# First attention of a two-layer transformer block: its order of work written in ticks, three search rounds, marks on VectorE

## What was changed

A group's work is placed by ticks: 72 ticks a group, a count of one tile on ScalarE in each. All 24 tiles are counted on ScalarE, in three rounds, each of two halves of 12 tiles; a half's `narrow` is spread over 6 or 8 ticks among other VectorE work, with semaphores in place of drains, and runs while the other half is counted. The ends of the search range are set at the first move (24 counts to either side) in place of being loaded. `mark` goes from GpSimd to VectorE. A group whose flag is raised first takes `count_again`, one more round on VectorE and the steps behind it, and `mark_slowly` only if the flag is still up.

```diff
-TURNS = 4
-SUB = 6
-CYCLE = TURNS * SUB
+TURN = 12
+CYCLE = 6 * TURN
...
+BEYOND = 24.0
+STEPS = (6, 8, 8)
+DAMPED = 0.9
+BEGIN, END = -27, CYCLE * (GROUPS - 1) + 224
...
+def due(now, begin, every=1, count=1):
+    return [(g, n) for g in range(GROUPS) for n in range(count) if CYCLE * g + begin + int(n * every) == now]
...
     @block.tensor
-                    pe.wait_ge(marked, TILES * g + 2 * NQ * (pair + 1))
...
+                for g, n in due(now, 152, 34, 2):
+                    weigh(2 * g + n)
+                for g, i in due(now, 119, 5.5, 12):
+                    turned_scores(g, i)
+                for g, tile in due(now, -27, 2.25, 4 * TB):
+                    scores(g, tile)
...
     @block.scalar
-                if tile == 0 and g + r:
-                    act.wait_ge(moved, 4 * g + r)
+                if tile % (TILES // 2) == 0:
+                    if k < 2:
+                        act.wait_ge(state_loaded[g % 2], 16 * (g // 2 + 1))
+                    if 6 * g + k >= 2:
+                        act.wait_ge(moved, 6 * g + k - 1)
...
+                for g, n in due(now, 0, 1, CYCLE):
+                    count(g, n // TURN, TILES // 2 * (n // TURN % 2) + n % TURN)
+                for g, i in due(now, 124, 5.5, 12):
+                    exps(g, i)
...
     @block.gpsimd
-            def mark(g, tile):
...
-                pool.tensor_scalar(drop[:, h, DROP_AT[t]:DROP_AT[t] + w], kept_scores(g, h, t), thr[:, col:col + 1],
-                                   None, ALU.is_lt).then_inc(marked, 1)
...
-                for tile in range(TILES):
-                    mark(g, tile)
...
     @block.vector
-                    if t and g >= 2:
-                        dve.wait_ge(marked, TILES * (g - 2) + 2 * (NQ * pair + t - 1) + side + 1)
...
+            def move(g, r, half, n):
+                now, end = state[g % 2], ends[g % 2]
+                mid, excess, slope = (now[:, c, half] for c in (MID, EXCESS, SLOPE))
+                low, high, w = end[:, 0:2, half], end[:, 2:4, half], half.stop - half.start
+                to, away = step[:, half], outside[:, half]
+                if n == 0:
+                    return dve.scalar_tensor_tensor(out=excess, in0=signs[:, half], scalar=-0.5, in1=half_width[:, half],
+                                                    op0=ALU.mult, op1=ALU.add)
+                if n == 1:
+                    dve.scalar_tensor_tensor(out=moves[:, :, half], in0=excess.unsqueeze(1).broadcast_to([P, 2, w]),
+                                             scalar=0.0, in1=upper[:, :, half], op0=ALU.is_gt, op1=ALU.is_equal)
+                    if r == 0:
+                        dve.memset(end[:, 1, half], BEYOND)
+                        dve.memset(end[:, 3, half], -BEYOND)
+                        dve.scalar_tensor_tensor(out=to, in0=excess, scalar=DAMPED, in1=slope, op0=ALU.mult, op1=ALU.mult)
+                    return dve.tensor_tensor(away, excess, excess, ALU.mult)
+                if n == 2:
+                    dve.tensor_scalar(away, away, NEAR, None, ALU.is_gt)
+                    if r == 0:
+                        return dve.tensor_tensor(to, to, mid, ALU.add)
+                if n == 3 and r == 0:
+                    dve.scalar_tensor_tensor(out=end[:, 0, half], in0=slope, scalar=-BEYOND, in1=to, op0=ALU.mult, op1=ALU.add)
+                    return dve.scalar_tensor_tensor(out=end[:, 2, half], in0=slope, scalar=BEYOND, in1=to,
+                                                    op0=ALU.mult, op1=ALU.add)
+                if n == (2 if r else 4):
+                    return dve.copy_predicated(end[:, :, half].rearrange("p (e z) c -> p e z c", e=2),
+                                               moves[:, :, half].bitcast(I32).unsqueeze(2).broadcast_to([P, 2, 2, w]),
+                                               now[:, MID:EXCESS + 1, half].unsqueeze(1).broadcast_to([P, 2, 2, w]))
+                if n == STEPS[r] - 1:
+                    return dve.copy_predicated(mid, away.bitcast(I32), to)
+                if n == 3:
+                    return dve.tensor_tensor(gap[:, :, half], high, low, ALU.subtract)
+                if n == 4:
+                    dve.reciprocal(share_of[:, half], gap[:, 1, half])
+                    return dve.tensor_tensor(to, end[:, 1, half], gap[:, 0, half], ALU.mult)
+                if n == 5:
+                    return dve.tensor_tensor(to, to, share_of[:, half], ALU.mult)
+                return dve.tensor_tensor(to, end[:, 0, half], to, ALU.subtract)
+            def narrow(g, k, n):
+                r, half = k // 2, slice(COLS // 2 * (k % 2), COLS // 2 * (k % 2 + 1))
+                before = 38 * g + (0, 5, 10, 17, 24, 31)[k]
+                if n == 0:
+                    dve.wait_ge(signed, 6 * g + k + 1)
+                    if before:
+                        dve.wait_ge(moved, 6 * g + k)
+                if before + n:
+                    dve.wait_ge(stepped, before + n)
+                if n < STEPS[r] - 1:
+                    move(g, r, half, n).then_inc(stepped, 1)
                 else:
+                    move(g, r, half, n).then_inc(moved, 1)
...
-            def count(g, t):
-                if t == 1:
-                    dve.wait_ge(state_loaded[g % 2], 16 * (g // 2 + 1))
...
+                if tile % (TILES // 2) == 0:
+                    dve.wait_ge(moved, 6 * g + 5 + tile // (TILES // 2))
...
+            def mark(g, tile):
+                h, t = tile_of(tile)
+                col, w = column(h, t), (t + 1) * P
+                if tile % (2 * NQ) == 0 and g >= 1:
+                    for side in range(2):
+                        dve.wait_ge(turned_ready[side], 12 * (g - 1) + 3 * (h // 2) + 3)
+                if tile == 0:
+                    dve.wait_ge(settled, 11 * g + 5)
+                dve.tensor_scalar(drop[:, h, DROP_AT[t]:DROP_AT[t] + w], kept_scores(g, h, t), thr[:, col:col + 1],
+                                  None, ALU.is_lt)
...
+            def count_again(g):
+                dve.tensor_scalar(state[g % 2][:, EXCESS, :], kept[:, :], -AIM, None, ALU.add)
+                dve.drain()
...
+                for tile in range(TILES):
...
+                    dve.tensor_tensor(below[:, 0, 0:w], kept_scores(g, h, t), above[:, 0, 0:w], ALU.subtract)
+                    dve.drain()
+                    dve.max(next8[:, col, :], below[:, 0, 0:w])
+                    dve.drain()
...
+                for tile in range(TILES):
+                    mark(g, tile)
...
+                    count_again(g)
...
+                    with dve.If(open_yet):
...
+            for now in range(BEGIN, END):
+                for k in range(6):
+                    for g, n in due(now, TURN * (k + 1), 1, STEPS[k // 2]):
+                        narrow(g, k, n)
+                for g, n in due(now, 106, 1, 11):
+                    threshold(g, n)
+                for g, n in due(now, 111, 1, 6):
+                    for tile in range(4 * n, 4 * n + 4):
+                        mark(g, tile)
+                for g, _ in due(now, 118):
+                    close_group(g)
+                for g, tile in due(now, 68, 1.5, TILES):
+                    last_count(g, tile)
+                for g, tile in due(now, 71, 1.5, TILES):
+                    next_eight(g, tile)
+                for g, tile in due(now, -26, 2.25, 4 * TB):
+                    row_max(g, tile)
...
```

More of the change, by code:

```diff
@@ L1504, in _ @@
             dve.memset(v_ones[:, :, :, :, HD:VW], 1.0)
-            dve.memset(guess[:, :, EXCESS, :], 0.0)
-            dve.memset(guess[:, :, HIGH + 1, :], 1.0 - AIM)
-            dve.tensor_reduce(in_head[:, :, :], ident[:, :].rearrange("p (z j d) -> p j z d", z=2, j=4), AX.X, ALU.add)
+            dve.tensor_reduce(in_head[:, :, :], ident[:, :].rearrange("p (z j d) -> p z j d", z=2, j=4), AX.X, ALU.add)
             for c in range(4):
@@ L1578, in make_guess @@
                 mean, var = (by_head(gb[g % 2][:, 32 * z + 32:32 * z + 32 + COLS]) for z in range(2))
-                mid, slope, low, high = (by_head(guess[:, g % 2, c, :]) for c in (MID, SLOPE, LOW, HIGH))
+                mid, slope = (by_head(guess[:, g % 2, c, :]) for c in (MID, SLOPE))
                 by_row = lambda c: select[:, :, c].unsqueeze(1).broadcast_to([P, 8, NQ])
@@ L1638 @@
 NEAR = 3.6 ** 2
-COUNTS = TILES - NQ
+BEYOND = 24.0
+STEPS = (6, 8, 8)
+DAMPED = 0.9
+BEGIN, END = -27, CYCLE * (GROUPS - 1) + 224
 def column(h, t):
-    return (2 * (h % 4) + h // 4) * NQ + t - 1
+    return NQ * h + t - 1
 def tile_of(n):
     return 2 * (n // (2 * NQ)) + n % 2, n // 2 % NQ + 1
[L1652 to L1663, removed]
+def due(now, begin, every=1, count=1):
+    return [(g, n) for g in range(GROUPS) for n in range(count) if CYCLE * g + begin + int(n * every) == now]
 def select_attention_loop(nc, name, x, ident, a, v_ones, wo, qk_far, guess_far, x_far):
@@ L1698, in select_attention_loop @@
         top = st.sb("top", [P, 2, 4, TB])
```

(182 more changed lines are left out.)

135 lines of the change are left out of this document (10 added, 125 removed).

## What the kernel has to compute

```python
draft = jnp.einsum('bhqd,bhkd->bhqk', qr, kr) + future_mask
_, draft_indices = jax.lax.top_k(draft, 128)          # 128 keys of each row stay
mask = mask.at[b_idx, h_idx, s_idx, draft_indices].set(0.0)   # elsewhere: finfo.min
attn = softmax(einsum(qr, kr) / sqrt(16) + mask)
out = einsum('bhqk,bhkd->bhqd', attn, v) ... @ Wo.T
```

## Where the time went without the edit

| what | value |
|---|---|
| median of three runs | 3225.39 us (3224.05 to 3227.07) |
| the profiled execution's own time | 3212.91 us |
| its span | 3211.2 us |
| busy: PE, DVE, ACT, POOL | 65%, 56%, 45%, 34% |
| mean granted TensorE clock | 0.673 |
| closing drain of `narrow` (L2150) | 64 times, starting from 465.6 to 1851.0 us |

### Its profile

How to read it: one execution, slowest core, us unless ns; L and a number is a source line. 1 busy time by engine, 2 the same in 40 slices (tenths; PEclk the granted TensorE clock), 3 DMA queues, 4 the chain that set the end, 5 groups by cost and what they waited for, 6 DMA issues and landing times. The chain is left out here.

```text
span 3211.2 us, 36634 instructions
## 1 busy us (share of the span) xinstructions
PE 2072.1 (65%) x9194; PEld 1216.4 (38%) x9194; DVE 1785.9 (56%) x6188; ACT 1432.5 (45%) x3951; POOL 1103.5 (34%) x1198
## 2 busy tenths in 40 slices
PE   3657732565666565656556574738567888889757
PEld 2536621232223222323223232526344544545335
DVE  4354447777765777677675643353445555554343
ACT  1121137777766777577766731112113333333412
POOL 0002204555654666356555660000033324333200
PEclk9857755555556555655556567958676787868769
DMA  2021110111111111111111010010121212221111
GB/s 70 0 99 58 67 52 24 32 32 32 32 36 39 32 31 33 43 32 32 32 31 37 17 62 24 0 20 0 68 79 57 71 57 68 60 66 50 29 21 52
DMA packets 106101, 135.00 MB, mean 42 GB/s; under 512 B 41384, under 2 KB 45608, under 8 KB 104976
## 3 DMA queue, kind: packets, MB, share of 16 engines
q1 hardware_dynamic: 105872, 132.58, 13.8%
HBM read 91.26 MB, written 41.22 MB: 41 GB/s over the span
## 5 line engine op out<-in xcount | busy, mean ns | idle before, releaser
L1983 ACT ACTIVATE at0l_sgn<-at0l_rest,at0l_state 128x256 bf16<-128x256 f32 (+2 forms) x672 | 403.2, 603 | 151.6 <-DVEq L2150 105.2
L1983 ACT ACTIVATE at0l_sgn<-x,at0l_state 128x256 bf16<-128x256 f32 (+2 forms) x672 | 403.2, 602 | 139.7 <-DVEq L2150 90.7
L1889 PE MATMUL at0l_turned<-at0l_q_stack,at0l_k_stack 50*128 50x512 f32 (+3 forms) x512 | 286.7, 560 | 268.6 <-ACT at0l_prob L1997 260.5
L1219 DVE CUSTOM_DVE_ANT_0 at1l_s<-at1l_s,at1l_causal 128x128 f32<-128x128 f32 (+3 forms) x512 | 241.4, 516 | 165.0 <-PE at1l_s L981 159.5
L1870 PE MATMUL at0l_s<-at0l_k_new,at0l_q_new 48*128 48x128 f32 (+3 forms) x512 | 207.8, 578 | 155.1 <-DVE at0l_top L2103 139.5
L1113 ACT ACTIVATE at1l_prob<-at1l_turned 128x512 f32<-128x512 f32 (+1 forms) x384 | 180.9, 523 | 260.9 <-PE at1l_turned L995 260.6
L2053 POOL TENSOR_TENSOR at0l_below<-at0l_rest,at0l_above 128x256 f32<-128x256 f32 (+2 forms) x216 | 194.1, 914 | 296.1 <-DVE at0l_above L2166 294.2
L2064 POOL TENSOR_SCALAR at0l_drop<-at0l_rest,at0l_thr 128x256 bf16<-128x256 f32 (+2 forms) x216 | 265.1, 1243 | 36.7 <-DVEq L2194 36.7
L1889 PEld LDWEIGHTS at0l_turned<-at0l_q_stack,at0l_k_stack 50*128 50x128 f32 x512 | 130.1, 254 | 357.7 <-ACT at0l_prob L1997 198.7
L2053 POOL TENSOR_TENSOR at0l_below<-x,at0l_above 128x256 f32<-128x256 f32 (+1 forms) x168 | 150.5, 915 | 309.1 <-DVE at0l_above L2166 307.1
L981 PE MATMUL at1l_s<-at1l_k_stack,at1l_q_stack 48*128 48x128 f32 (+3 forms) x512 | 149.9, 444 | 106.0 <-DVE at1l_top L1219 82.5
(11 more groups left out here) (593 smaller groups left out, 4579.8 us busy)
## 6 DMA issues: line engine op xcount, KB each, us to landing
at1l_qk_far<-at1l_roped SPq DMA_DIRECT2D x32, 512.0 KB, 3.0
at0l_q_new<-at_qk_far SPq DMA_DIRECT2D x192, 64.0 KB, 2.2
at0l_q_stack<-at_qk_far SPq DMA_DIRECT2D x192, 64.0 KB
at1l_q_stack<-at1l_qk_far SPq DMA_DIRECT2D x192, 64.0 KB, 2.3
at1l_k_stack<-at1l_qk_far SPq DMA_DIRECT2D x192, 64.0 KB, 2.2
at_qk_far<-at0p_roped SPq DMA_DIRECT2D x20, 512.0 KB, 2.8
at0l_k_new<-at_qk_far SPq DMA_DIRECT2D x192, 32.0 KB, 1.8
at0l_k_stack<-at_qk_far SPq DMA_DIRECT2D x192, 32.0 KB
```

Of the source, the lines that this page charges most:

```text
L1219: dve.tensor_tensor_reduce(s[k % 3][:, 0:w], s[k % 3][:, 0:w], causal[:, S - w:S], 1.0, 3 * NEG, ALU.add, ALU.max, top[:, p // 2 % 2, j, q ...
L1889: pe.matmul(bank[:, at:at + (TB - key) * P], k_st[row:row + ROWS, u % 2, key * P:(key + 1) * P], q_st[row:row + ROWS, 2 * (u % 2) + pair % ...
L1983: act.activation(sgn[:, n % 3, 0:w], kept_scores(g, h, t), ACT.Sign, scale=-1.0, bias=state[g % 2][:, MID, col:col + 1], accum_out=signs[: ...
```

## On the chip

Run time went down by 1.5%.

The changed kernel takes 3175.68 us, the median of four runs (3173.33 to 3177.92), against 3225.57 us before: ratio 0.9845, 95% interval 0.9828 to 0.9862. It is 50 us faster, by 1.5%; 2980 us had been forecast. The profiled execution has a span of 3172.7 us, 38.5 us less than before.

The account below looks back on a forecast made before the run. Latency bounded the first attention's loop before, with no engine full; VectorE would become fullest. From 3225 us, 224 us less over 16 groups and 20 us less behind the last narrow gave 2980 us, range 2890 to 3120.

Parts of the forecast that it names:

- forecast direction: Whole kernel: faster by over 0.2% at chance 0.87, within 0.2% at 0.02, slower by over 0.2% at 0.11.
- engine forecast to be the fullest: First attention's loop: DVE (VectorE) becomes the fullest engine, near 62 us a group.
- ACT loses 12 of 84 counts a group ... and most of that wait: First attention's loop: ScalarE loses 7.2 us of counts a group and most of 18.4 us of waiting before counts.
- DVE ends near 62 us a group: First attention's loop: VectorE, busy 60.5 us a group, gains 8.4 us of marks and loses 7.2 us of counts.
- Some 12 us of waits: First attention's loop: close_group and chunks of VectorE work denser than ScalarE's add some 12 us a group.
- 74 us a group. Over 16 groups that is 16 x 14 = 224 us less: First attention's loop: a group falls from 88.0 to 74 us, 224 us less over 16 groups.
- The denser order should save some 20 us more: Behind the last narrow: the loop's 159 us drain shortens by some 20 us through denser order.
- near 60 us a group by estimate: Rival: unsettled rows need count_again, near 60 us each; ten of 16 groups give 3580 us; slower, chance 0.11.

## Afterwards

### Why the prediction was wrong

The main cause of the measured outcome: the change took away most of ScalarE's wait for the moved thresholds, but it made VectorE's own program the limit of a group. So a plain group, one without an output batch (the output projection, after every fourth group), fell from 85.5 to 77.4 us only. And one group of 16 was sent through `count_again`, the slow extra round for a group whose flag is raised, which gave back 64.2 us of the 98 gained. The forecast direction and the engine forecast to be the fullest were right. With the flag never raised the kernel is at 0.968 of the time before (3111.6 against 3216.6 us) in place of 0.9845. That is 3121 us on the scale of the 3225.57 us before, still 140 us above the forecast of 2980, so the larger part of the miss lies in the groups that go their normal way. One part of the change cost time by itself: with the marks put back on GpSimd alone the kernel took 3117.1 us against 3216.6, a ratio of 0.969, 50 us less than the changed kernel. How the gain divides among the three rounds, the two halves and the order by ticks is not shown; no run undid one of them alone.

That VectorE is the limit is shown by three changes, each of which made its program shorter. With the flag's load and branch left out a plain group took 3.6 us less, 73.7 us; with the marks back on GpSimd VectorE was busy for 5.0 us less and a plain group took 5.0 us less, 72.4 us; with GpSimd's subtraction cut to 128 columns VectorE was busy for 5.5 us less and a group with the slow round took 5.0 us less. In the changed kernel a plain group is VectorE's 64.4 us of work, 3.7 us at the branch and 9.2 us of other idle time, 7.4 of them short waits for scores. These 9.2 us stay without the branch too (73.7 - 64.4 = 9.3), and with the marks on GpSimd all idle time together is still 13.0 us (72.4 - 59.4).

Point by point (ACT is ScalarE, DVE is VectorE):

- "ACT loses 12 of 84 counts a group ... and most of that wait": right. ScalarE's idle time before its counts fell from 142 to 48.8 us in a stretch of 681 us.
- "DVE ends near 62 us a group": 64.4. The rise was nearly right, its starting value was not. The forecast took 60.5 us and added 1.2; between flags VectorE was busy for 62.6 us of a plain group before, and the rise is 1.8. The 60.5 came from 681 us taken as 7.74 groups, where the flags count 7.45. A mark keeps VectorE busy for 0.35 us, as estimated. Not foreseen was that more small steps fall beside GpSimd's work and last longer: measured over their shortest records they are some 6.5 us longer a group, against 3.0 before.
- "Some 12 us of waits": 12.9, of which 3.7 are at the load and branch in `close_group`.
- "74 us a group. Over 16 groups that is 16 x 14 = 224 us less": this is the step that failed. The 14 us are 88.0 - 74, and 88.0 is a mean in which three batch groups of about 106.7 us stand, while the 12 us of waits in the 74 leave no room for a batch. A plain group was 85.5 and became 77.4, so the difference measured is 8.1 us: 2.5 us are missing at the upper value and 3.4 at the lower. The three batch intervals hardly shrank (108.2, 106.3, 105.5 before; 106.9, 106.0, 106.5 after), since VectorE stands idle in each for some 40 us, 33 of them waiting for scores, and there are 15 intervals, not 16. In place of 224 us the loop gained 98 + 0.6 between the flags and 10.1 before the first. Batches cost 29 us over a plain group now, 21 before. With three quarters of the projection's passes left out a batch interval is 95 us, and with its work placed 14 ticks later, largely behind the scores, two of three stay at 105.5 and 105.7, so moving it helps little.
- "The denser order should save some 20 us more" behind the last group: this failed too. 2.7 us more were spent, 74.1 in place of 71.4.
- A `count_again`, "near 60 us a group by estimate", which is held "unlikely": its price was nearly right: 64.2 us by the flags, 64.7 between the traces with and without it, with TensorE and GpSimd idle and ScalarE busy for 2.1 us in the 57.4 us between its two flags. Its frequency was one in 16. The chance was put on ten groups needing it; the case of one or two was left out of the sum. A slow path that stops every engine needs no majority of groups to cost more than half of the gain.

The sum closes on the traces: 98 us from plain groups and the last interval, 0.6 from batches, 10.1 from an earlier first flag, less 64.2 and 2.7, make 42 us, and the next stage starts at 1911.44 us in place of 1953.46. The spans differ by 38.5 us and the medians by 50; the profiled execution before, at 3212.91 us, was itself 12.7 us below its median.

### What to carry to other kernels

Take the period of a pipelined loop from a marker that occurs once a turn, sort its intervals by kind, and set a forecast for one kind against that kind alone, never against the mean. Where a rewrite removes waits between engines, look next at the sum of the fullest engine's program: here, one microsecond off VectorE was about one microsecond off the group, and the marks had been moved on to exactly that engine. Count the groups in a stretch by such a marker before you divide busy time by their number. Price a rare path at least once in the expected sum if it stops all engines.

### What the hardware showed

Many small VectorE steps with two inputs that start beside GpSimd's subtraction end only just behind it. VectorE's and then GpSimd's timeline of the changed kernel:

```profile
1003.99 0.87 DVE L2069 SCALAR_TENSOR_TENSOR at0l_state<-at0l_signs,at0l_half_width 128x12 f32<-128x12 f32 x1
1004.78 0.73 DVE L2124 TENSOR_SCALAR_CACHE_REDUCE at0l_above<-x,at0l_state 128x512 bf16<-128x512 f32 x1
...
1005.92 0.88 DVE L2072 SCALAR_TENSOR_TENSOR at0l_moves<-at0l_state,at0l_upper 128x24 f32<-128x24 f32 x1
```

```profile
1003.68 1.15 POOL L2016 TENSOR_TENSOR at0l_below<-x,at0l_above 128x512 f32<-128x512 f32 x1 [1.03 <-DVE at0l_above L2124]
1005.60 1.16 POOL L2016 TENSOR_TENSOR at0l_below<-x,at0l_above 128x512 f32<-128x512 f32 x1 [0.77 <-DVE at0l_above L2124]
```

The subtraction ends at 1004.83 and the step at 1004.86; the next pair at 1006.76 and 1006.80. In the kernel with the shorter subtraction the same two steps had 0.15 and 0.16 us:

```profile
1220.87 0.15 DVE L2070 SCALAR_TENSOR_TENSOR at0l_state<-at0l_signs,at0l_half_width 128x12 f32<-128x12 f32 x1
...
1222.08 0.16 DVE L2073 SCALAR_TENSOR_TENSOR at0l_moves<-at0l_state,at0l_upper 128x24 f32<-128x24 f32 x1
```

In one plain group (1003.99 to 1081.27 us) nine steps were stretched so, to between 0.51 and 0.88 us, each ending 0.02 to 0.07 us behind a subtraction. Eight of them have two inputs; the ninth is a cast with one. The count with one input and an accumulated sum, 0.73 us for 512 columns, is as long beside a subtraction as away from it.

The Trainium skill, "SBUF — State Buffer", section "Who interferes with whom", says that a VectorE instruction with two SBUF inputs contends with a GpSimd instruction that reads SBUF, and that the port pair they share is an exclusive lock. This trace agrees, with 0.16 us alone and 0.87 us beside a subtraction. So the small steps of `narrow`, which the change spread among other work, cost most where that work is the pair of a VectorE count and a GpSimd subtraction.

The drain, the load of the flag and the branch on VectorE left 3.7 us idle in a group, though the branch was taken in one group of 16 only; with the load and the branch left out the 3.7 us were gone.
